# Two attentions on eight cores: turned probabilities through memory, row sums in three banks, values in float32r halves

**Trace summary.** How to read it: one execution, slowest core, us unless ns; L and a number is a source line. 1 busy time by engine, 2 the same in 40 slices (tenths; PEclk the granted TensorE clock), 3 DMA queues, 4 the chain that set the end, 5 groups by cost and what they waited for, 6 DMA issues and landing times.

```text
span 86.2 us, 1660 instructions; the slowest of 8 cores (82.4 to 86.2 us)
## 1 busy us (share of the span) xinstructions
PE 77.2 (90%) x482; PEld 58.2 (68%) x482; DVE 58.5 (68%) x141; ACT 48.5 (56%) x182; POOL 40.6 (47%) x61
## 2 busy tenths in 40 slices
PE   5999999999899999999999999955999999999400
PEld 5996959798589987469588269941259742699300
DVE  1001584999999989999998999980019514436990
ACT  6012457978549999999897992888042005500000
POOL 4980005541070897479997976488006000004370
PEclk9999999999999999999999999999569999999995
DMA  0999999899940000146355555454554300000033
GB/s 0 307 155 299 312 274 327 295 327 344 116 40 6 0 4 0 37 119 148 84 122 126 132 122 142 120 122 118 124 139 118 76 0 0 8 0 0 22 107 122
DMA packets 5194, 10.59 MB, mean 123 GB/s; under 512 B 1088, under 2 KB 1984, under 8 KB 5184
## 3 DMA queue, kind: packets, MB, share of 16 engines
q1 hardware_dynamic: 5184, 10.47, 46.4%
HBM read 6.01 MB, written 0.52 MB: 76 GB/s over the span
## 4 chain that ended last, share of the span: by engine, by line
PE 41%; SPq 22%; DVE 17%; issue 7%; DMA 4%; POOL 4%; POOLq 1%; ACT 1%; DVEq 0%
SPq L319 22%; PE bank L1042 8%; DMA pt<-blocks 4%; PE bank L852 4%; PE bank L1034 4%; PE bank L839 3%; DVE keys_lo L665 3%; PE bank L895 3%; POOL probs L357 3%; PE bank L1055 2%; PE bank L1008 2%; PE bank L1059 2%; PE bank L1057 2%; PE bank L870 2%; DVE neg_max L697 2%
## 5 line engine op out<-in xcount | busy, mean ns | idle before, releaser
L357 POOL TENSOR_TENSOR probs<-exps,inv_sums 128x512 f32<-128x512 f32 (+1 forms) x32 | 22.1, 718 | 12.4 <-DVE inv_sums L704 12.3
L503 ACT ACTIVATE exps<-bank,neg_max 128x154 f32<-128x154 f32 x64 | 24.4, 415 | 3.2 <-DVE neg_max L697 3.0
L503 ACT ACTIVATION_READ_ACCUMULATOR exps<-bank,neg_max 128x1 f32 x64 | 14.8, 232 | 0.0
L697 DVE TENSOR_REDUCE neg_max<-bank 128x2 f32<-128x308 f32 x32 | 13.8, 460 | 0.2
L579 DVE TENSOR_TENSOR cT_lo<-bank,cT_hi 128x512 fp32r<-128x512 f32 (+1 forms) x10 | 5.5, 580 | 9.7 <-ACT cT_hi L421 9.6
L421 ACT ACTIVATE cT_hi<-bank 128x512 fp32r<-128x512 f32 (+1 forms) x10 | 4.5, 521 | 10.6 <-PE bank L1042 10.6
L995 PE MATMUL bank<-keys_hi,qT_hi 128*128 128x308 f32 x32 | 10.0, 313 | 0.1
L999 PE MATMUL bank<-keys_hi,qT_lo 128*128 128x308 f32 x32 | 9.8, 306 | 0.3 <-DVE qT_lo L579 0.3
L997 PE MATMUL bank<-keys_lo,qT_hi 128*128 128x308 f32 x32 | 9.8, 307 | 0.0
L714 DVE STREAM_TRANSPOSE blocks<-probs 128x640 f32<-128x640 f32 x12 | 9.6, 822 | 0.2 <-POOL probs L357 0.2
L1042 PE MATMUL bank<-pt,v_main 128*64 128x512 f32 (+1 forms) x40 | 9.5, 601 | 0.0
(11 more groups left out here) (102 smaller groups left out, 161.2 us busy)
## 6 DMA issues: line engine op xcount, KB each, us to landing
pt<-blocks SPq DMA_DIRECT2D x48, 80.0 KB, 2.1
pt<-packed_dram SPq DMA_DIRECT2D x4, 512.0 KB, 11.5
wq_raw<-packed_dram SPq DMA_DIRECT2D x2, 512.0 KB, 11.7
wo_raw<-packed_dram SPq DMA_DIRECT2D x2, 512.0 KB, 15.3
blocks<-packed_dram SPq DMA_DIRECT2D x2, 256.0 KB, 5.6
x_cols<-packed_dram SPq DMA_DIRECT2D x2, 256.0 KB, 6.0
out_dram<-yT SPq DMA_DIRECT2D x4, 128.0 KB, 2.0
first<-packed_dram SPq DMA_DIRECT2D x1, 416.0 KB, 3.6
```

What stands on the lines that cost most here:

```text
L357: last = pool.tensor_tensor(dst, exps[:, s % RING, :, start:start + width], inv_sums[:, t, :].unsqueeze(2).broadcast_to([P, HG, width]), A ...
L503: last = act.activation(exps[:, s % RING, h, :], bank_of("scores", s, pair)[:, a * J:(a + 1) * J], ACT.Exp, bias=neg_max[:, t, h:h + 1], a ...
L697: dve.tensor_reduce(neg_max[:, t, 2 * pair:2 * pair + 2], two, AX.X, ALU.max, negate=True)\
```

**Timings so far.**

| | before |
|---|---|
| device time, median of 3 (us) | 88.17 (87.46 to 89.41) |
| profiled execution, its own time (us) | 88.05 |
| its span, slowest core (us) | 86.2 (the eight: 82.4 to 86.2) |
| PE busy | 77.2 us, 90% |
| VectorE busy | 58.5 us, 68% |
| ScalarE busy | 48.5 us, 56% |
| GpSimd busy | 40.6 us, 47% |
| DMA: moved | 10.59 MB, 5194 packets |
| chain that ended last: SyncE's queue at the moves (L319) | 22% |

**Computes.**

```python
def _L0(left, right, Wq, Wk, Wv):
    q, k, v = left @ Wq, right @ Wk, right @ Wv
    attn = softmax(q @ k.T * 256 ** -0.5)
    return attn @ v + left

def _L1(Q, K, V, W_Q, W_K, W_V, W_O, ln_gamma, ln_beta):   # Q: 4x1024x256, K = V: 4x154x256
    Qh, Kh, Vh = heads(Q @ W_Q), heads(K @ W_K), heads(V @ W_V)      # 16 heads of 64
    scores = Qh @ Kh.T / sqrt(64) + triu(-1e9, k=1)
    out = concat(softmax(scores) @ Vh) @ W_O
    x = Q + out
    return (x - mean(x)) * rsqrt(var(x) + 1e-5) * ln_gamma + ln_beta
```

**Patch.** The change has five parts:

- Group 3 is turned like the others (`SHUFFLED` 3 to 4). TensorE's transposes of it and their copies are not in the lists any more.
- The blocks of one step go out as one DMA to a buffer in DRAM as soon as VectorE has turned them (`put`), and four DMAs per range bring them back onto their partitions (`fetch`). The buffer between is a ring of four steps instead of two groups.
- The row sums lie in three banks: tiles 0 and 1, tile 2, tile 3.
- The values of the second attention are three float32r passes. Context and value weights are split into halves by ScalarE, GpSimd and VectorE for it, in space that `cT` takes later.
- The inverse deviation is a square root on ScalarE and a reciprocal on VectorE, where GpSimd had an addition and a power.

The order lists and the bank list are new throughout. Of them only the ends of the TensorE list and the SyncE and GpSimd lists are shown.

```diff
-SHUFFLED = 3
+SLOTS = 4
+SHUFFLED = 4
 RANGES = (((0, NT),), ((0, NT),), ((0, NT),), ((0, 2), (2, NT)))
-SUMS = ((0, 1), (2, 3))
+SUMS = ((0, 1), (2,), (3,))
...
     "tensor": """
...
-        scores 11 1, scores 12 0, attend 0 0, keep 0, keep 1, scores 12 1, project 0 3, project 0 2,
-        project 0 1, scores 13 0, project 1 3, scores 14 0, scores 13 1, project 1 0, scores 14 1, project 0 0,
-        scores 15 0, project 1 1, project 1 2, scores 15 1, attend 1 0, turn 12, turn 13, turn 14, project 3 3,
-        project 3 2, project 3 0, project 2 2, project 2 0, project 2 3, turn 15, attend 3 0, attend 3 1,
-        attend 2 0, project 3 1, project 7 0, project 2 1, project 6 1, project 7 1, project 4 1, project 5 0,
-        project 6 0, project 4 0, project 5 1, project 4 2, project 5 3, project 7 2, project 7 3, project 5 2,
-        project 6 2, project 4 3, project 6 3""",
+        scores 11 1, scores 12 0, scores 12 1, scores 13 1, scores 13 0, attend 0 0, scores 14 1, scores 14 0,
+        scores 15 1, scores 15 0, attend 1 0, keep 0, keep 1, project 1 0, project 1 2, project 3 2,
+        project 3 1, project 3 0, project 2 0, keep 2, project 1 3, project 2 2, project 0 2, project 2 1,
+        project 0 1, project 3 3, project 2 3, project 0 0, project 1 1, attend 2 0, attend 3 0, project 5 1,
+        project 4 1, project 5 0, project 4 0, project 6 1, project 7 1, project 6 0, project 7 0, attend 3 1,
+        project 5 2, project 4 2, project 6 2, project 7 2, project 6 3, project 5 3, project 0 3, project 7 3,
+        project 4 3""",
...
     "gpsimd": """
-        wq_hi 1, wq_hi 0, wq_lo 0, y_lo 0, wq_lo 2, wo_hi 0, norm 0, norm 1, norm 2, norm 3, wq_lo 3, norm 4,
-        wo_lo 0, norm 5, norm 6, norm 7, wo_lo 3, norm 8, norm 9, wo_lo 2, norm 10, norm 11, norm 12, norm 13,
-        norm 14, norm 15, rstd 0, rstd 1, rstd 2, rstd 3""",
+        wq_hi 1, ctx_hi, wq_lo 1, y_lo 0, wv_lo 3, wv_lo 1, wv_lo 0, wq_lo 2, norm 0, norm 1, norm 2, wv_lo 2,
+        norm 3, wq_lo 3, wo_hi 2, norm 4, norm 5, norm 6, norm 7, wo_lo 2, norm 8, norm 9, wo_lo 1, norm 10,
+        norm 11, norm 12, norm 13, wo_lo 0, norm 14, wo_hi 3, norm 15""",
     "sync": """
-        move 0, move 1, move 2, store 0, store 1, store 2, store 3""",
+        put 0, put 1, put 2, put 3, fetch 0 0, put 4, put 5, put 6, put 7, fetch 1 0, put 8, put 9, put 10,
+        put 11, put 12, put 13, fetch 2 0, fetch 3 0, put 14, put 15, fetch 3 1, store 0, store 2, store 1,
+        store 3""",
...
-        return ("values", 0), ("values", 1), ("values_tail",)
+        return (*(("wv_lo", c) for c in range(4)), ("values_tail",))
...
-        blocks = sb("blocks", [P, 2, BLOCKS, NT, HG + 1, TR])
+        blocks = sb("blocks", [P, SLOTS, BLOCKS, HG + 1, TR])
...
+        passage = [nc.dram_tensor(f"passage{g}", (BLOCKS, P, NT, (HG + 1) * TR), F32, kind="Internal").ap()
+                   for g in range(SHUFFLED)]
...
-            def move(g):
-
-                for t in range(NT):
-                    sp.wait_ge(*done("shuffle", g * NT + t))
+            def put(s):
+
+                g, t = divmod(s, NT)
+                sp.wait_ge(*done("shuffle", s))
+                sp.dma_start(passage[g][:, :, t, :].rearrange("b p f -> p b f"),
+                             blocks[:, s % SLOTS].rearrange("p b h n -> p b (h n)")).then_inc(passed[s % SLOTS], 16)
+
+            def fetch(g, r):
+
+                tiles = range_tiles(g, r)
                 for item in readers_before(g):
                     sp.wait_ge(*done(*item))
-                for a in range(BLOCKS):
-                    for b in range(BLOCKS):
-                        sp.dma_start(pt[b * TR:(b + 1) * TR, g % 2, a], blocks[a * TR:(a + 1) * TR, g % 2, b])\
-                          .then_inc(moved[g], 16)
+                for s in range(g * NT + tiles.start, g * NT + tiles.stop):
+                    sp.wait_ge(passed[s % SLOTS], 16 * (s // SLOTS + 1))
+                for b in range(BLOCKS):
+                    sp.dma_start(pt[b * TR:(b + 1) * TR, g % 2, :, tiles].rearrange("p a t h n -> p a t (h n)"),
+                                 passage[g][b, :, tiles].rearrange("(a p) t f -> p a t f", a=BLOCKS))                      .then_inc(moved[g][r], 16)
...
-            def inverse_deviation(t):
-
-                pool.wait_ge(*done("moments", t))
-                pool.tensor_scalar(var_eps[:, t:t + 1], mean_var[:, t, 1:2], EPS, None, ALU.add).then_inc(var_ready, 1)
-                pool.wait_ge(var_ready, done("rstd", t)[1])
-                pool.tensor_tensor(rstd[:, t:t + 1], var_eps[:, t:t + 1], minus_half[:, :], ALU.pow)\
-                    .then_inc(made["rstd"], 1)
...
+            def root_table():
+
+                act.activation(spread[:, 0:1], eps[:, :], ACT.Sqrt).then_inc(made["root_table"], 1)
+
+            def deviation(t):
+                act.wait_ge(*done("moments", t))
+                act.wait_ge(*done("root_table"))
+                act.activation(spread[:, t:t + 1], mean_var[:, t, 1:2], ACT.Sqrt, bias=eps[:, :])\
+                    .then_inc(made["deviation"], 1)
...
             def shuffle(s):
                 g, t = divmod(s, NT)
                 dve.wait_ge(*done("norm", s))
-                if t == 0 and g >= 2:
-
-                    dve.wait_ge(moved[g - 2], 16 * BLOCKS * BLOCKS)
-                elif s < RING:
+                if s >= SLOTS:
+
+                    dve.wait_ge(passed[s % SLOTS], 16 * (s // SLOTS))
+                if s < RING:
                     dve.wait_ge(probs_blank, RING)
...
+            def inverse_deviation(t):
+                dve.wait_ge(*done("deviation", t))
+                dve.reciprocal(rstd[:, t:t + 1], spread[:, t:t + 1]).then_inc(made["rstd"], 1)
...
             def values(h):
-                pe.wait_ge(loaded[f"wv{h}h"], 16)
                 free_bank("values", h)
-                whole(bank_of("values", h)[:, :], lambda k: ctx[:, k, 0:JM], lambda k: wv_s[:, h, k, :])\
-                    .then_inc(made["values"], 1)
+                rows = bank_of("values", h)[:, :]
+                for part, (c, w) in enumerate(((0, 0), (0, 1), (1, 0))):
...
+                    for k in range(KD):
+                        last = pe.matmul(rows, ctx_s[c][:, k, :], wv_parts[w][:, h, k, :],
+                                         start=part == 0 and k == 0, stop=part == 2 and k == KD - 1)
+                last.then_inc(made["values"], 1)
```

More of the change, by code:

```diff
@@ L43 @@
     "tensor": """
[L44 to L48, removed]
@@ L49 @@
-        scores 9 0, queries 6, values 1, queries 7, scores 9 1, scores 10 0, scores 11 0, scores 10 1,
-        scores 11 1, scores 12 0, attend 0 0, keep 0, keep 1, scores 12 1, project 0 3, project 0 2,
-        project 0 1, scores 13 0, project 1 3, scores 14 0, scores 13 1, project 1 0, scores 14 1, project 0 0,
-        scores 15 0, project 1 1, project 1 2, scores 15 1, attend 1 0, turn 12, turn 13, turn 14, project 3 3,
-        project 3 2, project 3 0, project 2 2, project 2 0, project 2 3, turn 15, attend 3 0, attend 3 1,
@@ L54 @@
-        attend 2 0, project 3 1, project 7 0, project 2 1, project 6 1, project 7 1, project 4 1, project 5 0,
-        project 6 0, project 4 0, project 5 1, project 4 2, project 5 3, project 7 2, project 7 3, project 5 2,
-        project 6 2, project 4 3, project 6 3""",
-    "scalar": """
[L58 to L66, removed]
@@ L67 @@
-    "vector": """
[L68 to L82, removed]
@@ new lines @@
+        warm, keys0 0, keys0 1, mix 0, mix 1, scores0 0, scores0 1, scores0 2, scores0 3, values0_main,
+        values0_tail, turn0 0, turn0 1, turn0 2, turn0 3, keys 0, keys 1, y 0, y 1, keys 2, queries 1,
+        queries 0, queries 2, scores 0 0, scores 0 1, scores 1 1, scores 1 0, queries 3, scores 2 1, scores 2 0,
+        scores 3 1, scores 3 0, scores 4 1, scores 4 0, scores 5 1, keys 3, scores 5 0, queries 5, scores 6 1,
+        queries 4, scores 6 0, scores 7 1, scores 7 0, queries 6, scores 8 1, scores 8 0, scores 9 1,
@@ new lines @@
+        values_tail, values 0, scores 9 0, scores 10 0, queries 7, scores 10 1, values 1, scores 11 0,
+        scores 11 1, scores 12 0, scores 12 1, scores 13 1, scores 13 0, attend 0 0, scores 14 1, scores 14 0,
+        scores 15 1, scores 15 0, attend 1 0, keep 0, keep 1, project 1 0, project 1 2, project 3 2,
+        project 3 1, project 3 0, project 2 0, keep 2, project 1 3, project 2 2, project 0 2, project 2 1,
+        project 0 1, project 3 3, project 2 3, project 0 0, project 1 1, attend 2 0, attend 3 0, project 5 1,
@@ new lines @@
+        project 4 1, project 5 0, project 4 0, project 6 1, project 7 1, project 6 0, project 7 0, attend 3 1,
+        project 5 2, project 4 2, project 6 2, project 7 2, project 6 3, project 5 3, project 0 3, project 7 3,
+        project 4 3""",
+    "scalar": """
+        keys0_out 1, mix_out 1, exp0 1, exp0 2, exp0 0, exp0 3, values0_main_hi, values0_tail_hi, turn0_tail_hi,
```

(147 more changed lines are left out.)

**Forecast.** The prediction took full VectorE in the softmax stage and the queue of 48 transfers behind it to set the end. Gains of 6.7 us less 3.4 us gave 3.3 us off, about 84.9 us, range 81.8 to 88.4.

**Effect.** Slower: a run takes 13.6% more time than it did.

| | before | changed |
|---|---|---|
| device time, median of 4 runs (us) | 88.79 (87.46 to 89.93) | 101.5 (100.23 to 101.98) |
| ratio, 95% interval | | 1.136 (1.106 to 1.166) |
| span of the slowest core (us) | 86.2 | 99.7 |
| PE busy, share of the span | 77.2 us, 90% | 79.5 us, 80% |
| DMA moved | 10.59 MB in 5194 packets | 17.13 MB in 14217 packets |

Executions of a kernel fall into a faster and a slower state; the ratio compares those of the faster one only, and the medians are over all four runs, so 101.5 over 88.79 is not quite 1.136.

What follows compares the result with a forecast made beforehand.

Steps and rivals of the forecast that it cites:

- The queue of 48 issues holds up group 1; 36 issues spread out will bring it in time: SyncE transfers before group 1's attention: 48 moves at 0.66 us, 31.82 us; 16 writes and 20 reads should arrive in time.
- TensorE gets back 1.93 us of idling and 1.5 us of low clock: TensorE at group 1's attention: idle 1.93 us ends, and full clock returns 0.34 of about 4.5 us, 1.5 us.
- 2.2 us less for the transposes of group 3: TensorE: the fourth group's transposes leave it, four tiles of five at 0.11 us, 2.2 us less.
- The tail after the last product shrinks by 1.1 us: Kernel end: one row tile instead of two, square root and reciprocal for two GpSimd steps, 2.95 to about 1.8 us.
- 3.4 us of projections and sums move behind the last scores: TensorE after the last scores: seven projections (three 0.12 us matmuls each) and eight 0.11 us transposes, 3.4 us added.
- The strongest way to the other side: Last group's path through memory, 640-byte pieces: ends late, TensorE idle 5 us at low clock, about 90 us; chance 0.17.

**Why the prediction was wrong.**

**The main cause.** The passage through memory moves 10.5 MB through the DMA engines where 3.9 MB went directly. They are full (a share of 0.98 to 1.10, at 214 to 255 GB/s) in 24 of the 34 us from 46 to 80 us, so a write of 320 KB that lands in 2.5 us alone lands in 7.8 to 10.5 us, and every group needs a write and a read one after the other. With a quarter of those bytes, in a quarter of the pieces, but all 36 transfers, their order and their waits kept, the kernel took 82.9 us and not 101.5. With all the bytes in fewer, larger pieces (2560 bytes instead of 640 for the writes) it took 97.8 us, so most of this goes with the bytes.

**What of it the runs share out.** The passage alone, for groups 0 to 2 in the kernel before, took 93.5 us against 88.1, 5.4 us of the 12.7 us lost. The changed kernel with only group 3's crossing left out took 98.7 us. These two kernels move the same 7.9 MB and differ by 5.2 us, although the other parts of the change gain when transfers are cheap. Their traces show the difference as waiting: TensorE waits 5.7 us for reads in the first, and 11.8 us in the second. The new lists put all projections behind the attention of group 1, where the old list has eight of them ahead of it, and they leave no work of group 3 that is free of memory ahead of group 2, so less covers a late landing. That it is the lists is argued from the traces; no run changed them alone.

**Step by step.**

- *The queue of 48 issues holds up group 1; 36 issues spread out will bring it in time.* This step failed, and it decided the outcome. The diagnosis of the kernel before holds: 0.66 us per issue, 31.8 us. But the issues were counted and the bytes were not: the time for 10.5 MB through the DMA engines stood in the sum at nothing. Before, a direct move of 80 KB landed in 2.1 us (median), and DMA share was 0.54. Now the queue stands for up to 9 us between issues, and group 1 comes at 64.8 us, where it came at 59.1 before. With a quarter of the bytes the same 36 issues did bring it in time: its attention started at 54.5 us, without a wait.
- *TensorE gets back 1.93 us of idling and 1.5 us of low clock.* It lost instead: 12.8 us of waiting for reads, and a granted clock of 0.56 from 60 to 70 us and of 0.50 from 80 to 84.5 us.
- *2.2 us less for the transposes of group 3.* They are gone, but they had been work that needed no transfer.
- *The tail after the last product shrinks by 1.1 us.* Right: 1.82 us for the last tile against 2.95 for the last two.
- *3.4 us of projections and sums move behind the last scores.* The lists move eight projections and not seven, so by the same prices it is 3.8 us. Their cost came out as waiting: they no longer fill the time before group 1's reads land, and TensorE waits 8.60 us there, against 4.61 in the kernel before with only the passage put in.
- *The strongest way to the other side: a tile crosses memory twice in small pieces, the last group comes late, 5 us idle, about 90 us, with a chance of 0.17.* The crossing was the right cause, with the wrong place and size. It is groups 1 and 2 that come late, not group 3, the last; leaving group 3's crossing out saves about 2.8 us only. The bytes weigh more than the pieces of 640 bytes: with pieces of 2560 bytes the kernel took 97.8 us. The arithmetic was to hand: VectorE turned a tile every 2 us or so in the kernel before (twelve from 31.1 to 53.7 us), and 655 KB written and read per 2 us are over 300 GB/s, an estimate, at which the engines in the loading stage had been full (310 GB/s at a share of 0.97, from 10 to 20 us of the kernel before).

The other parts of the change do not cost time when the transfers are cheap: the changed kernel with a quarter of the bytes is 5.2 us below the kernel before, where 3.3 us had been forecast. It is no clean test of that sum, since its 2.6 MB are less than the 3.9 MB of the old direct moves, and no run shows what each part is worth.

**What to carry to other kernels.**

Fewer and larger issues only help while the DMA engines have room: before trading issues for bytes, divide the bytes of each step by the step's time and hold that against the rate at which the trace shows the engines full. A landing time measured on idle engines (2.5 us here) must not be used for a stage that fills them. And when a stage gets a slower supply, put work that needs nothing from it ahead of the wait in the engine's list, as the old list did with eight projections ahead of group 1 and with group 3 ahead of group 2.

**What the runs showed of the hardware.**

- Full DMA engines carried 310 GB/s when they loaded from memory (share 0.97 in the kernel before), and 214 to 255 GB/s when writes to memory and reads from it were mixed (share 0.98 to 1.10), on the slowest core with all eight at work. The row of the loading stage, from the table of stretches of the kernel before:

```profile
10.00:20.00 10.00, 10.00 (x72) 8.41 (x71) 8.05 (x19) 7.30 (x20) 3.74 (x4) 1.00 0.97 310
```

- The Trainium skill, "HBM Reference", section "Specifications (TRN2)", gives about 358 GB/s as one core's share of the memory; the mixed traffic here stayed 29 to 40% below it. The direct moves of the kernel before ran at 130 GB/s with a share of 0.54, which is about 240 GB/s for a full share (an estimate, if the rate goes with the share), so the lower rate is perhaps not due to memory. Whether the core's engines or the memory shared by the cores set that limit stays open, since no run kept some of the cores quiet.
- In these mixed stretches 3.9 MB less of writes, in a quarter of the pieces, were worth 8.4 us, and 3.9 MB less of reads then 10.2 us.
- VectorE's longest wait, 8.88 us at a full ring, was worth nothing that can be told from the spread: 100.87 us (99.96 to 101.89) with the ring of seven against 101.5 (100.23 to 101.98).
